# The second layer norm done by groups of four batches inside the attention loop

**Profile.** The page is one execution under the profiler, slowest core; times in us unless marked ns, Lnnn a source line. Parts: engine busy times, 40 slices in busy tenths (PEclk is TensorE's granted clock), DMA queues, the critical chain, the costliest instruction groups (busy, mean ns, idle before and its releaser), DMA issues. The chain is left out here.

```text
span 2240.3 us, 48003 instructions
## 1 busy us (share of the span) xinstructions
PE 1988.9 (89%) x17971; PEld 1330.8 (59%) x17971; DVE 1240.0 (55%) x2010; ACT 1058.7 (47%) x2528; POOL 613.6 (27%) x1292
## 2 busy tenths in 40 slices
PE   3999999999999869999749999998499998988984
PEld 2777777777777658887624655555144554544542
DVE  4666656566566445554452333333445776766775
ACT  1565556555566533333223444444144554545554
POOL 1344334343343300000911333333001112121214
PEclk6999999999999979999657999999599999999995
DMA  2000000000000010000000000000000000000000
GB/s 78 20 11 11 10 19 10 10 10 10 19 0 1 1 39 1 0 0 0 1 0 1 2 0 0 0 0 2 0 1 2 2 4 5 7 4 7 4 6 15
DMA packets 17324, 17.51 MB, mean 8 GB/s; under 512 B 11568, under 2 KB 13776, under 8 KB 17168
## 3 DMA queue, kind: packets, MB, share of 16 engines
q1 hardware_dynamic: 17168, 15.43, 2.4%
HBM read 13.32 MB, written 2.10 MB: 7 GB/s over the span
## 5 line engine op out<-in xcount | busy, mean ns | idle before, releaser
L461 PE MATMUL pc<-cv_h,cv_ws 128*128 128x512 f32 x2112 | 558.7, 410 | 10.2 <-POOL cv_h L337 10.2
L461 PEld LDWEIGHTS pc<-cv_h,cv_ws 128*128 128x128 f32 x2112 | 387.5, 192 | 110.2 <-POOL cv_h L334 9.4
L1893 DVE TENSOR_REDUCE mx_mx<-mx_pS 128x8 f32<-128x1024 f32 x128 | 150.7, 1219 | 71.8 <-PE mx_pS L1618 70.2
L638 DVE SCALAR_TENSOR_TENSOR cv_h<-pa,cv_h 128x512 fp32r<-128x512 f32 x256 | 164.6, 683 | 40.1 <-ACT cv_h L526 40.1
L805 PE MATMUL ml_p<-ml_z1s,ml_w2s 128*128 128x512 f32 x768 | 179.8, 393 | 0.0
L805 PEld LDWEIGHTS ml_p<-ml_z1s,ml_w2s 128*128 128x128 f32 x768 | 144.2, 189 | 29.5
L526 ACT ACTIVATE cv_h<-pa 128x512 fp32r<-128x512 f32 x256 | 137.8, 588 | 49.5 <-PE pa L415 32.5
L540 ACT ACTIVATE tok<-pt 128x128 f32<-128x128 f32 x448 | 117.7, 280 | 80.5 <-PE pt L427 80.5
L320 POOL CAST cv_h<-cv_h 128x508 fp32r<-128x508 f32 x64 | 38.9, 607 | 416.0 <-DVE cv_h L638 416.0
L1748 ACT ACTIVATE mx_exT<-mx_pS 128x1024 f32<-128x1024 f32 x128 | 124.1, 1021 | 51.1 <-PE mx_pS L1633 51.0
L533 ACT ACTIVATE tok<-pc,cv_bc 128x512 f32<-128x512 f32 x112 | 77.1, 689 | 119.5 <-PE pc L461 119.5
(11 more groups left out here) (275 smaller groups left out, 3950.4 us busy)
## 6 DMA issues: line engine op xcount, KB each, us to landing
cv_xw<-x SPq DMA_DIRECT2D x16, 512.0 KB, 3.5
out<-tok SPq DMA_DIRECT2D x16, 128.0 KB, 2.0
weights<-mlp_w SPq DMA_DIRECT2D x1, 1024.0 KB, 8.0
feat<-w SPq DMA_DIRECT2D x1, 512.0 KB, 6.0
feat<-w SPq DMA_DIRECT2D x2, 256.0 KB, 6.8
weights<-masks SPq DMA_DIRECT2D x1, 512.0 KB, 3.6
weights<-ffq SPq DMA_DIRECT2D x1, 320.0 KB, 3.8
weights<-mlp_w SPq DMA_DIRECT2D x1, 256.0 KB, 5.1
```

The lines of the kernel that those rows point to most:

```text
L461: m = pe.matmul(pc[:, b, :], ws[:, a, first_tap[kind] + k, :], src[k][:, c], start=(at == 0), stop=(at == total - 1))
L638: dve.scalar_tensor_tensor(phases0(buf, LO, q), windows0(q), 0.0, phases0(buf, HI, q).bitcast(F32), ALU.max, ALU.subtract).then_inc(s_a0fr ...
L1893: dve.tensor_reduce(mx[:, :, :].rearrange("p e (n c) -> p n e c", c=HP)[:, ns, :, DH], pS[:, ns, :].rearrange("p n (e t) -> p n e t", e=NE ...
```

**Timings so far.**

| | before |
|---|---|
| time, median of 3 runs | 2246.06 us (2243.89 to 2250.18) |
| profiled execution | 2242.05 us, span 2240.3 us |
| TensorE matmul busy | 1988.9 us, 89% of the span |
| VectorE busy | 1240.0 us, 55% |
| ScalarE busy | 1058.7 us, 47% |
| GpSimd busy | 613.6 us, 27% |
| attention phase, last norm, mix from | 1167.8, 1568.7, 1591.6 us |

**Reference program.**

```python
def _layernorm(x, axis=-1, eps=1e-05):
    m = jnp.mean(x, axis=axis, keepdims=True)
    v = jnp.var(x, axis=axis, keepdims=True)
    return (x - m) / jnp.sqrt(v + eps)
...
    h = h + _L0_attn_ref(_layernorm(h, axis=-1), ...)   # 8 heads, softmax over 128 tokens
    h = h + _L0_ffn_ref(_layernorm(h, axis=-1), ...)    # projections, 4x4 causal softmaxes, gate, small MLP, norm, gate
    return h
```

**Change tried.**

- Three steps after a group's last batch has entered the attention loop, the group is normed there: VectorE sums the group's `tok` and centres it into `xn` (lag 6 from the group's first batch), ScalarE squares it and VectorE sums the squares (lag 7), GpSimd makes `(v + eps) ** -0.5` with a power, and VectorE scales (lag 8). `xn` of the first norm is overwritten, and `norm_phase` is no longer called a second time. The loop is run for five extra steps instead of two.
- The mix's bf16 identity and its two mask tables are made by VectorE at the start of the attention phase.
- The first group's projections in the mix are written to seven different banks instead of one, so that a matmul no longer waits for the eviction of the one before.

The diff, without unchanged lines and semaphore declarations:

```diff
@@ -1090,14 +1090,15 @@
-def attn_phase(nc, sem, wts, xn, tok):
+def attn_phase(nc, sem, wts, xn, tok, eye, tables):
...
-    LAG = 2
+    LAG = 5
+    NL = 4
@@ -1121,6 +1122,8 @@
+        total, spread, mhalf = tmp("total", [P, GB]), tmp("spread", [P, GB]), tmp("mhalf", [P, 1])
+        squares = tmp("squares", [P, GB, D])
@@ -1147,6 +1151,19 @@
+        def group_at(it, r, has, lag):
+            if not has(lag) or (r - lag) % GB:
+                return None
+            return it * 2 + (r - lag) // GB
+        def group_in(t, h):
+            return t[:, h * GB:(h + 1) * GB, 0:D] if isinstance(h, int) else t[:, bass.ds(h * GB, GB), 0:D]
+        def over(a):
+            return a[:, :].unsqueeze(2).broadcast_to((P, GB, D))
@@ -1182,6 +1199,14 @@
+                h = group_at(it, r, has, 7)
+                if h is not None:
+                    pool.wait_ge(s_n, h * NL + 3)
+                    mark(pool, s_poolmark)
+                    pool.tensor_scalar(spread[:, :], spread[:, :], 1.0 / D, EPS, ALU.mult, ALU.add).then_inc(s_nvar, 1)
+                    pool.wait_ge(s_nvar, h + 1)
+                    mark(pool, s_poolmark)
+                    pool.tensor_tensor(spread[:, :], spread[:, :], mhalf[:, 0:1].broadcast_to((P, GB)), ALU.pow).then_inc(s_nstd, 1)
@@ -1282,6 +1307,10 @@
+                h = group_at(it, r, has, 7)
+                if h is not None:
+                    act.wait_ge(s_n, h * NL + 2)
+                    act.activation(squares[:, :, :], group_in(xn, h), ACT.Square).then_inc(s_nsq, 1)
@@ -1309,6 +1338,24 @@
+            dve.memset(mhalf[:, :], -0.5).then_inc(s_prep, 1)
+            dve.tensor_copy(eye[:, :], ident[:, :])
+            for k, table in enumerate(tables):
+                dve.tensor_copy(table[:, :, :, :], wts["masks"][:, k * NH:(k + 1) * NH, :].unsqueeze(2).broadcast_to((P, NH, NE, P)))
+            def summed(h):
+                dve.wait_ge(s_add, (h + 1) * GB)
+                dve.tensor_reduce(total[:, :], group_in(tok, h), AX.X, ALU.add).then_inc(s_n, 1)
+                dve.wait_ge(s_n, h * NL + 1)
+                dve.scalar_tensor_tensor(group_in(xn, h), over(total), -1.0 / D, group_in(tok, h), ALU.mult, ALU.add).then_inc(s_n, 1)
+            def squared(h):
+                dve.wait_ge(s_nsq, h + 1)
+                dve.tensor_reduce(spread[:, :], squares[:, :, :], AX.X, ALU.add).then_inc(s_n, 1)
+            def scaled(h):
+                dve.wait_ge(s_nstd, h + 1)
+                dve.tensor_tensor(group_in(xn, h), group_in(xn, h), over(spread), ALU.mult).then_inc(s_n, 1)
@@ -1316,6 +1363,10 @@
+                for lag, work in ((8, scaled), (7, squared), (6, summed)):
+                    h = group_at(it, r, has, lag)
+                    if h is not None:
+                        work(h)
@@ -1351,12 +1402,11 @@
-        ident, masks, hlw, hlbc, hlb = (wts[n] for n in ("ident", "masks", "hlw", "hlb_col", "hlb"))
+        ident, hlw, hlbc, hlb = (wts[n] for n in ("ident", "hlw", "hlb_col", "hlb"))
...
-        eye = tmp("eye", [P, P], BF16)
-        causal, causalT = (tmp(n, [P, NH, NE, P], BF16) for n in ("causal", "causalT"))
+        causal, causalT = tables
@@ -1405,6 +1455,8 @@
+        FIRST_BANKS = [pM[:, :], pS[:, 0, :], pS[:, 1, :], pS[:, 2, :], pS[:, 3, :], pO[:, :], pG[:, :], pM[:, :]]
@@ -1524,7 +1576,7 @@
-            pe.wait_ge(s_prep, 5)
+            pe.wait_ge(s_prep, 2)
@@ -1538,35 +1590,38 @@
-            def piece(g, k, gp):
+            def piece(g, k, first=False):
+                to = FIRST_BANKS[k] if first else pM[:, :]
...
-                        m = pe.transpose(pM[:, p * P:(p + 1) * P], pair(xs, p), ident[:, :])
+                        m = pe.transpose(to[:, p * P:(p + 1) * P], pair(xs, p), ident[:, :])
...
-                    pe.wait_ge(s_qev, g * QP + k)
+                    pe.wait_ge(s_qev, min(k, KSX + 1) if first else g * QP + k)
...
-                            m = pe.matmul(pM[:, :].rearrange("p (q h s) -> p q h s", h=2, s=P)[:, :, h, :], hlw[:, h, :],
+                            m = pe.matmul(to.rearrange("p (q h s) -> p q h s", h=2, s=P)[:, :, h, :], hlw[:, h, :],
...
-                            m = pe.matmul(pM[:, b * P:(b + 1) * P], sxT[:, b * P:(b + 1) * P], wv[:, :], start=True, stop=True)
+                            m = pe.matmul(to[:, b * P:(b + 1) * P], sxT[:, b * P:(b + 1) * P], wv[:, :], start=True, stop=True)
...
-                        m = pe.matmul(pM[:, :], wqk[:, NE if k == KK else k - KQ, :], sxT[:, :], start=True, stop=True)
+                        m = pe.matmul(to, wqk[:, NE if k == KK else k - KQ, :], sxT[:, :], start=True, stop=True)
...
-            piece(0, KX, 0)
+            piece(0, KX, True)
...
-            pe.wait_ge(s_resid, 1)
...
-                piece(0, k, 0)
+                if k == QP - 1:
+                    pe.wait_ge(s_resid, 1)
+                piece(0, k, True)
+            pe.wait_ge(s_qev, QP - 1)
@@ -1677,19 +1732,20 @@
-            def take(g, k, gp):
+            def take(g, k, gp, first=False):
+                src = FIRST_BANKS[k] if first else pM[:, :]
...
-                    act.activation(xT[:, :], pM[:, 0:TWO], ACT.Copy).then_inc(s_qev, 1)
+                    act.activation(xT[:, :], src[:, 0:TWO], ACT.Copy).then_inc(s_qev, 1)
...
-                    act.activation(sxT[:, :], pM[:, :], ACT.Identity, bias=hlbc[:, 0:1]).then_inc(s_qev, 1)
+                    act.activation(sxT[:, :], src, ACT.Identity, bias=hlbc[:, 0:1]).then_inc(s_qev, 1)
...
-                    act.activation(dst, pM[:, :], ACT.Copy).then_inc(s_qev, 1)
+                    act.activation(dst, src, ACT.Copy).then_inc(s_qev, 1)
...
-                take(0, k, 0)
+                take(0, k, 0, True)
@@ -1761,13 +1817,10 @@
-            dve.tensor_copy(eye[:, :], ident[:, :]).then_inc(s_prep, 1)
-            for k, table in enumerate((causal, causalT)):
-                dve.tensor_copy(table[:, :, :, :], masks[:, k * NH:(k + 1) * NH, :].unsqueeze(2).broadcast_to((P, NH, NE, P))).then_inc(s_prep, 1)
...
-            dve.wait_ge(s_prep, 4)
+            dve.wait_ge(s_prep, 1)
@@ -1917,14 +1970,6 @@
-def ffn_all(nc, sem, wts, tok, out):
-    with ExitStack() as ph:
-        xn = ph.enter_context(nc.sbuf_tensor("f_xn", [P, B, D], F32))
-        norm_phase(nc, sem, "n2", tok, xn)
-        mix_phase(nc, sem, wts, xn, tok, out)
@@ -2080,8 +2125,10 @@
-            attn_phase(nc, sem, wts, xn, tok)
-        ffn_all(nc, sem, wts, tok, out)
+            eye = ph.enter_context(nc.sbuf_tensor("eye", [P, P], BF16))
+            tables = [ph.enter_context(nc.sbuf_tensor(n, [P, NH, NE, P], BF16)) for n in ("causal", "causalT")]
+            attn_phase(nc, sem, wts, xn, tok, eye, tables)
+            mix_phase(nc, sem, wts, xn, tok, out, eye, tables)
```

More of the change, by code:

```diff
@@ L1132, in attn_phase @@
         s_y, s_w, s_half, s_add = (sem("at_" + n) for n in ("y", "w", "half", "add"))
+        s_n, s_nsq, s_nvar, s_nstd = (sem("at_" + n) for n in ("n", "nsq", "nvar", "nstd"))
         PIECES = {(0, 1): 0, (1, 0): 1, (2, 0): 2, (2, 1): 3, (3, 0): 4}
@@ L1329, in _, with mix_phase @@
             steps(dve, B, LAG, 8, body)
-def mix_phase(nc, sem, wts, xn, tok, dram):
+def mix_phase(nc, sem, wts, xn, tok, dram, eye, tables):
     GB = BANK // P
@@ L1598, in through_pM @@
                     ge(pe, s_tev, tokens_before(it, r, slot))
-                    piece(g + 1, piece_at(it, r, slot), 1 - gp)
+                    piece(g + 1, piece_at(it, r, slot))
                 at = token_at(it, r, has, slot)
```

**Outcome.** Change in run time: -0.86%.

The changed kernel takes 2227.8 us (median, 2224.05 to 2233.30), the kernel before 2246.84 us in the same comparison. The ratio is 0.9914, with a 95% interval of 0.9897 to 0.9932: 19 us less, 15 to 23 us by the interval. The profiled execution of the changed kernel took 2225.56 us and has a span of 2223.7 us, 16.6 us less than the span before.

The account below looks back on a forecast made before the run. The prediction took the un-overlapped stretch between attention loop and mix, the second layer norm and its phase changes, to lie wholly on the path. It summed 2246 - 19 - 2.7 - 4 + 1 + 1 = 2222 us, range 2213 to 2232.

Parts of the forecast that it names:

- The norm's tail: Between attention loop and mix: only the last group of four normed behind the last add, 4.5 us, saving about 19 us.
- The mix's constants: Mix start: tables and small identity made in VectorE's early idle time, TensorE starting 0.8 us after the copy; saves 2.7 us.
- The first projections: First group's projections in the mix: a bank each removes five 0.78 us waits and most of the residual's; about 4 us.
- 1 us of it given back by the clock: Mix start: clock rises as long after TensorE's start as before, so more first loop steps run slow; about 1 us.
- The work in the loop: Attention loop: 1.5 us a group in VectorE's idle gaps, reciprocal pushed some 0.4 us; costs 0 to 0.1 us a group.
- The case that the prediction named for a slower kernel: Attention loop: in-order waits reach every group's product, two steps losing 1.5 us each, 48 us, about 2269 us; slower: 0.04.
- the predicted -24: Whole kernel: savings of 19, 2.7 and 4 us less two costs of 1 us, from 2246 to 2222 us.

**Why the prediction was right, and which of its terms were not.**

It named 2222 us, with 2213 to 2232; the time is 2227.8 us and the direction is right. That it came so near is in part luck: two of its terms were wrong by some 8 us each, in opposite directions. The main cause is the one it gave. The second layer norm no longer stands between the attention phase and the mix: the stretch from GpSimd's last add to the mix's first copy fell from 23.30 to 4.16 us. Making the constants earlier and giving the first projections seven banks took another 2.6 and 9.1 us from the path. Half of the norm's gain was given back: the attention phase grew from 400.5 to 410.0 us, because GpSimd's power, which makes the reciprocal root of the variance, was put where two engines had to wait for it. With the norm whole again between the phases, banks and constants kept, the kernel took 2233.95 us (ratio to the kernel before 0.9945); with the norm in the loop, but the scaling a step later and the power ahead of the next step's adds, it took 2218.15 us (0.9874; the changed kernel has 0.9914).

- **The norm's tail, predicted -19 us: -19.1 us.** The estimate of 4.5 us for norming the last group behind the last add was good, though its VectorE passes took 0.42 us each and not 0.35; it takes 4.16 us with the phase change.
- **The mix's constants, predicted -2.7 us: -2.6 us.** The two tables and the identity run in VectorE's idle time early in the attention phase (with the norm taken out of the loop and the constants left in, the phase took 400.50 us, against 400.47 in the kernel before), and TensorE starts 0.89 us after the copy instead of 3.53.
- **The first projections, predicted -4 us and 1 us of it given back by the clock: -9.1 us, and a further -1.3 us in the first steps of the loop.** The mechanism was right, and the term was mis-sized. It counted only the waits: five times 0.78 us and 0.65 us for the residual. But projections that follow one another also overlap their ends: in the stream one starts 1.71 us after the one before, where one alone took 2.05 (ends of matmuls are modelled, but the evictions bear it out: the first began 2.09 us after the stream, the next 1.70 us later). Through one bank it was 2.83 us from start to start. Five times 0.34 us are 1.7 us. The rest, some 2.8 us, is the clock, which the prediction took to rise as long after TensorE's start as before. The last 3.0 us before the masks ran at its upper level, where a projection starts 0.85 us after the one before instead of 1.71. In the four profiles with seven banks the clock rose 10.1, 10.5, 11.3 and 11.6 us after TensorE's start, and the stretch to the masks took 13.30, 13.51, 13.92 and 14.07 us; the 11.3 us came after an idle time of TensorE of 27.5 us, the others after 8.4 us. With one bank the clock rose after 25.8 us (in the kernel before, after 30.2 us of idle time) and after 30.6 us (in the changed kernel with one bank put back, after 8.4 us). What the banks changed is that TensorE had hardly a pause between its projections. The Trainium skill, "TensorE: Matmul & The Clock Gate", section "Step-by-step: what each phase is for", says that a lone matmul can't hide the time in which its last columns leave the array, while in a stream the next one's start covers it; the 2.05 and 1.71 us here agree.
- **The work in the loop, predicted 0 to 0.1 us a group, 1 us in all: 9.6 us, 0.60 a group. This step failed.** It compared VectorE's passes with VectorE's idle time and followed one wait, that of the first reduction for the add, which did stay hidden. It left out where the two GpSimd operations for the reciprocal root stand. They take 0.19 and 1.02 us, run behind the four adds of their step, and end 1.1 to 1.2 us after TensorE's sums are ready for the reciprocal. The scaling waits for them (48.2 us in 16 groups), the reciprocal stands behind the scaling, and the product `at_yw`, which TensorE waits for, comes 0.5 to 0.8 us late, of which the next step makes up some 0.1. In the same step GpSimd's copy of the next group stands behind the power too, and TensorE's transposes wait some 0.6 us for it.
- **The two waits hid each other.** With the scaling alone moved one step later, VectorE's wait fell to 1.6 us, but the attention phase only to 408.8 us, for TensorE still waited 8.0 us for the copy. With the power moved as well, behind the copy and ahead of the next adds, VectorE's wait stayed at 1.6 us, TensorE's was gone, and the phase took 400.54 us, as long as without any norm in it. So the added work itself costs nothing there; its place did. The case that the prediction named for a slower kernel, waits in order that reach the product in every group, did come, at 0.60 us a group and not at the 3 us by which it reckoned 48 us.
- **The sum.** The terms measured in the traces come to -19.1 - 2.6 - 9.1 - 1.3 + 9.6 = -22.5 us, near the predicted -24, since two errors of some 8 us cancelled. The measured difference of 19 us is smaller by 3.5 us. The stretches that the change does not touch, the mix from its second batch on, differ by 4 us between two profiles of the kernel before (607.1 and 611.1 us), and took 613.1 us in the profile of the changed kernel. Against the first profile, one step of the mix was 3.0 us longer (17.42 us, where its like took 13.9 to 15.0 us in every other profile), the last stretch 4.3 us longer, and the other steps 1.3 us shorter. The last stretch took 59.48 and 62.81 us in the kernel before and 63.25 to 64.09 us with the change or a part of it; whether the change has a share in that stays open.

**What to carry to other kernels.**

Work that fits an idle gap by its length may still lengthen the loop by its place: for each operation put into an engine's order, write down what stands behind it in the same step, on that engine and on those that wait for it, the copies for the next group included. When taking a wait away changes little, look for a second one of the same size in the same step before giving up the cause. And when a short series of matmuls runs through one PSUM bank, count with what a bank each saves beyond the waits: the overlap of neighbours, and a clock that may rise sooner.

**What was not expected of the hardware.**

- A power of 128x4 numbers takes GpSimd 1.02 us, where its multiply and add of the same 128x4 takes 0.19 us and its add of 128x256 numbers 0.72 us.
- The granted clock fell at different moments near the end in two executions of the unchanged kernel, 9.1 and 1.6 us behind the same VectorE operation, while its rise, 25.8 us after TensorE's start in the mix, was the same in both. In the 10 us before the fall TensorE's longest pause was 2.06 us in the first and 1.83 us in the second. The Trainium skill, "TensorE: Matmul & The Clock Gate", section "What's actually happening", says that how much of a run's start passes at the lower clock differs between runs of one kernel. The two traces here show such a difference for the fall, and none for the rise; in the four kernels with seven banks the rise came 10.1 to 11.6 us after the start.
- In the mix, the first step of a loop round that follows another one takes 13.9 to 17.4 us (17.4 once, in the changed kernel's profile), where its neighbours take 8.4 to 9.3 us. In part of that time TensorE's masks wait for nothing that the profile shows, in the kernel before for instance:

```profile
1889.80 0.40 PE L1536 MATMUL mx_pS<-mx_causal,mx_eye 32*32 32x512 bf16 x5 [2.27 <-issue]
```

The attention loop shows no such step. The DMA queue that carries instructions (q8 of the profile) moved 16 KB packets at 1884.05, 1887.38 and 1891.34 us here. In each of the three such steps of this kernel three packets came 3.1 to 4.0 us apart; elsewhere in the mix's loop they stand 5.8 to 13.0 us apart, and in the attention loop none came for 244 us. That the step waits for code is not shown, for no run tried it.
